# An adaLN-conditioned local-attention kernel: the prelude's loads, waits and conditioning rearranged

**Profile.** One profiled execution on the slowest core, in us unless ns is written; L12 is line 12 of the kernel. 1 busy time (PEld: TensorE's weight loads), 2 busy tenths in 40 slices (PEclk: granted clock), 3 DMA queues, 4 the chain that ended last, 5 costly groups with the idle time before them and its releaser, 6 DMA issues.

```text
span 2145.8 us, 96665 instructions
## 1 busy us (share of the span) xinstructions
PE 1975.3 (92%) x43413; PEld 1322.2 (62%) x43546; DVE 1571.2 (73%) x2521; ACT 1035.1 (48%) x1797; POOL 1243.8 (58%) x1531
## 2 busy tenths in 40 slices
PE   3899999999999999999999999999999888898896
PEld 1466666666666666666666676666666654455453
DVE  3788889888878888888888888887888523434243
ACT  1556566565656565656656565655565421111110
POOL 2877777776767777767767777767788400000000
PEclk8999999999999999999999999999999979999998
DMA  3010011101101101111010100101010100000000
GB/s 106 12 43 33 33 62 43 53 23 42 61 34 45 41 33 52 45 50 43 23 62 33 63 33 33 62 33 49 36 43 23 43 11 1 1 6 1 6 6 6
DMA packets 22651, 76.49 MB, mean 36 GB/s; under 512 B 3680, under 2 KB 5216, under 8 KB 21984
## 3 DMA queue, kind: packets, MB, share of 16 engines
q1 hardware_dynamic: 22240, 70.30, 8.8%
HBM read 18.91 MB, written 1.05 MB: 9 GB/s over the span
## 4 chain that ended last, share of the span: by engine, by line
PE 82%; DVE 6%; issue 5%; ACT 2%; DVEq 0%; POOL 0%; POOLq 0%; ACTq 0%
PE big L453 24%; PE big L505 14%; PE big L462 8%; PE low L519 8%; PE big L735 7%; PE big L481 6%; PE low L559 6%; PE low L569 3%; ACT gates L908 2%; DVE sq L1161 2%; DVE kept_part L1158 2%; PE big L475 2%; PE low L528 1%; PE low L534 1%; DVE new_part L1159 1%
## 5 line engine op out<-in xcount | busy, mean ns | idle before, releaser
L453 PE MATMUL big<-wqkv_s,x 128*128 128x512 f32 x1152 | 565.4, 620 | 19.7 <-issue 10.2
L337 POOL TENSOR_TENSOR rot<-rot 128x1024 f32<-128x1024 f32 x192 | 453.2, 2360 | 62.8 <-DVE rot L1011 62.5
L359 POOL TENSOR_TENSOR rot<-rot,rn 128x1024 f32<-128x1024 f32 x192 | 365.3, 1903 | 11.5 <-POOL rn L353 0.2
L505 PEld LDWEIGHTS big<-v,probT 32*32 32x32 f32 x24576 | 263.8, 104 | 164.3 <-issue 124.4
L505 PE MATMUL big<-v,probT 32*32 32x64 f32 x24576 | 310.5, 226 | 42.9 <-issue 38.8
L453 PEld LDWEIGHTS big<-wqkv_s,x 128*128 128x128 f32 x1152 | 207.4, 194 | 207.0 <-issue 181.7
L794 ACT ACTIVATE sq<-big 128x1024 f32<-128x1024 f32 x192 | 196.6, 1024 | 164.0 <-PE big L453 164.0
L1010 DVE TENSOR_TENSOR rot<-big,tab 128x1024 f32<-128x1024 f32 x192 | 233.0, 1213 | 43.8 <-ACT sq L794 35.1
L1020 DVE TENSOR_REDUCE ss<-sq 128x16 f32<-128x1024 f32 x192 | 229.7, 1215 | 18.1 <-ACT sq L794 16.7
L1011 DVE TENSOR_TENSOR rot<-big,tab 128x1024 f32<-128x1024 f32 x192 | 232.9, 1213 | 0.0
L735 PEld LDWEIGHTS big<-sq,cellh 128*128 128x128 f32 x1020 | 134.0, 190 | 159.6 <-DVE sq L1161 159.6
(11 more groups left out here) (127 smaller groups left out, 2822.9 us busy)
## 6 DMA issues: line engine op xcount, KB each, us to landing
kT<-kT SPq DMA_DIRECT2D x48, 512.0 KB, 3.5
v<-v SPq DMA_DIRECT2D x48, 512.0 KB, 3.4
wqkv_s<-wk SPq DMA_DIRECT2D x6, 512.0 KB, 3.5
wqkv_s<-wq SPq DMA_DIRECT2D x6, 512.0 KB, 3.5
wqkv_s<-wv SPq DMA_DIRECT2D x6, 512.0 KB, 3.9
wo_s<-wo SPq DMA_DIRECT2D x6, 512.0 KB, 3.5
w_s<-w SPq DMA_DIRECT2D x6, 341.0 KB, 3.3
w_s<-w SPq DMA_DIRECT2D x6, 192.0 KB, 3.6
```

The costliest lines, as they stand in the source:

```text
L337: pool.tensor_tensor(rot[:, buf, :], rot[:, buf, :], rot2[:, buf, :], ALU.add).then_inc(s["add_" + name], 1)
L359: pool.tensor_tensor(kv_order(rot[:, buf, :]), kv_order(rot[:, buf, :]), rn[:, t, :].unsqueeze(2).broadcast_to([P, HEADS, DH]), ALU.mult). ...
L453: mm = pe.matmul(big[:, slot, 512 * half:512 * half + 512], x[:, g, 2 * c + w].rearrange("p b i -> p (b i)"), wqkv_s[:, INNER * k + 512 * ...
L505: mm = pe.matmul(big[32 * row:32 * row + 32, slot, 256 * b + 64 * q:256 * b + 64 * q + 64], probT[32 * b:32 * b + 32, w, h % 2, h // 2, ha ...
```

**Old kernel.**

| quantity | value |
|---|---|
| device time, median of 3 runs | 2145.77 us (2144.8 to 2152.26) |
| profiled execution, its own time | 2147.56 us |
| its span in the trace | 2145.8 us |
| busy: PE, VectorE (DVE), ScalarE (ACT), GpSimd (POOL) | 92%, 73%, 48%, 58% |
| share of the chain that ended last: PE, DVE, issue | 82%, 6%, 5% |
| granted clock of TensorE, first slice of 40 | 0.8 |
| granted clock, 20 to 30 us, 30 to 40 us | 1.00, 0.66 |

**Computes.**

```python
def cond0(x, y, weight):                       # first stage, made by the prelude
    ys = y / sqrt(128)
    d = rsqrt(einsum('bi,io->bo', ys * ys, weight * weight) + 1e-8)
    return einsum('bsi,io->bso', x * ys[:, None, :], weight) * d[:, None, :]

def ffn0(x, ...):
    for i in range(6):
        x = attn_layer(shift_tokens(x), Wqkv[i], ...) + x     # 16 heads of 64, windows of 32
        x = ffn_layer(shift_tokens(x), ...) + x               # layer norm, W1, gelu, W2
    return x
...
# then a gated recurrent cell over time (weights 256 x 256, bias), and the quantised 128 x 128 projection
```

**Patch.**

- The 14 loads get semaphores by purpose, the input is loaded in two halves (sequences 0 to 3 and 4 to 7), and the condition and its weights are issued first. The K and Q weights of layer 0, the scales, the identity and the masks are issued by ScalarE instead of SyncE. The cell's loads come last.
- The condition multiplies the rows of the weights (`wb`, eight 128x128 matrices in the place of `v[0]`) and not the input. TensorE projects sequence by sequence, both halves of the features for each; the boundary token takes eight matmuls of one column in the place of one of eight columns. The squares of the condition and its weights are ScalarE's.
- The scaling out of PSUM goes by groups of four sequences, half on VectorE and half on ScalarE. TensorE's first projection waits for group 0's four alone.
- The nine operations on the cell's weights stand at the end of VectorE's iteration 0.
- GpSimd clears the small tiles first, and the block of `v[0]` once `wb` has been read.

```diff
-        xf = sb("xf", [P, B, T])
+        xfull = sb("xfull", [P, B, T + 1])
+        xf = xfull[:, :, 1:T + 1]
...
-        xm = v[0][:].rearrange("p w x -> p (w x)")[:, 0:B * (T + 1)].rearrange("p (b t) -> p b t", b=B)
+        wb = v[0][:].rearrange("p w x -> p (w x)")[:, 0:B * D].rearrange("p (b o) -> p b o", b=B)
...
-            for dst, src in ((xf[:], xT), (cnd[:, 0, :], condT), (wc_s[:], w_cond), (base_tab[:], tables),
-                             (mask_f[:], masks), (id_f[:], ident),
-                             (cellx[:], w_cell[0:P, :]), (cellh[:], w_cell[P:2 * P, :]),
-                             (cellb[:], b_cell), (bo_s[:], b_out),
-                             (wq_s[:], w_out.rearrange("o (k j) -> o k j", k=4)),
-                             (h0[:], condT), (small_s[:], smalls.rearrange("l p k -> p l k")),
-                             (sc_s[:].rearrange("p l k d -> p (l k d)"),
-                              scales.rearrange("l k d -> (l k d)").partition_broadcast(P))):
-                sp.dma_start(dst, src).then_inc(loaded, 16)
+            sp.dma_start(cnd[:, 0, :], condT).then_inc(ld_cond, 16)
+            sp.dma_start(wc_s[:], w_cond).then_inc(ld_cond, 16)
+            for g in range(NG):
+                sp.dma_start(xf[:, GB * g:GB * g + GB, :], xT[:, GB * g:GB * g + GB, :]).then_inc(ld_x[g], 16)
+            sp.dma_start(base_tab[:], tables).then_inc(ld_tab, 16)
+            sp.dma_start(small_s[:], smalls.rearrange("l p k -> p l k")).then_inc(ld_small, 16)
 
             def load_part(l, k, name):
                 sp.dma_start(wqkv_s[:, INNER * k:INNER * (k + 1)], (wq, wk, wv)[k][l]).then_inc(s_w[name], 16)
@@ -263,12 +271,14 @@
             def load_w2(l):
                 sp.dma_start(w2_s[:].rearrange("p k n -> p (k n)"), w2[l]).then_inc(s_w["w2"], 16)
 
-            load_part(0, 1, "K")
-            load_part(0, 0, "Q")
             load_part(0, 2, "V")
             load_wo(0)
             load_w1(0)
             load_w2(0)
+            for dst, src in ((cellx[:], w_cell[0:P, :]), (cellh[:], w_cell[P:2 * P, :]), (cellb[:], b_cell),
+                             (bo_s[:], b_out), (h0[:], condT),
+                             (wq_s[:], w_out.rearrange("o (k j) -> o k j", k=4))):
+                sp.dma_start(dst, src).then_inc(ld_cell, 16)
...
-            for g in range(NG):
-                pool.memset(kT[g][:, 0], 0.0)
-            pool.memset(v[1][:, 0, :], 0.0)
-            pool.memset(xm[:, :, 0], 0.0)
-            pool.memset(x1[:, :, 0], 0.0)
-            pool.memset(spread_w[:], 1.0 / D)
-            pool.memset(ones[:], 1.0)
+            pool.memset(consts[:, 2:3], 1e-8)
             pool.memset(warm[:], 1.0)
+            pool.memset(xfull[:, :, 0], 0.0)
             pool.memset(floor[:], 1e-24)
             pool.memset(consts[:, 3:4], -1e-24)
             pool.memset(consts[:, 4:5], float(2 ** 20 * 1e-24))
             pool.memset(three_halves[:], 1.5)
             pool.memset(consts[:, 0:1], float(9.5 * np.log(2.0)))
-            pool.memset(consts[:, 1:2], 1e-5)
-            pool.memset(consts[:, 2:3], 1e-8).then_inc(ready, 1)
+            pool.memset(consts[:, 1:2], 1e-5).then_inc(ready, 1)
+            for g in range(NG):
+                pool.memset(kT[g][:, 0], 0.0)
+            pool.memset(v[1][:, 0, :], 0.0)
+            pool.memset(x1[:, :, 0], 0.0)
+            pool.memset(spread_w[:], 1.0 / D)
+            pool.memset(ones[:], 1.0).then_inc(ready, 1)
...
-            pool.wait_ge(loaded, 16 * N_LOADS)
+            pool.wait_ge(ready, 2)
+            pool.wait_ge(ld_tab, 16 * 2)
             make_tables(0)
-            pool.wait_ge(ready, 2)
+
+            pool.wait_ge(mm_x, 2)
+            pool.memset(v[0][:, 0, :], 0.0).then_inc(ready, 1)
...
-            pe.wait_ge(dve_at, 5)
-            pe.matmul(low[:, 0, 0:B], wc2[:], cnd[:, 2, :], start=True, stop=True).then_inc(pe_at, 1)
-            pe.wait_ge(dve_at, 13)
+            pe.wait_ge(squared, 2)
+            pe.matmul(low[:, 0, 0:B], wc2[:], cnd[:, 2, :], start=True, stop=True).then_inc(mm_cond, 1)
             pe.wait_ge(ready, 1)
-            for half in range(2):
-                rows = slice(64 * half, 64 * half + 64)
-                for b in range(B):
-                    pe.matmul(big[rows, b // 4, 256 * (b % 4):256 * (b % 4) + 256], wc_s[:, rows],
-                              xm[:, b, 1 - half:1 - half + T], start=True, stop=True, skip_group_check=True)
-            pe.matmul(big[64:P, 2, 0:B], wc_s[:, 64:P], xm[:, :, T], start=True, stop=True,
-                      skip_group_check=True).then_inc(pe_at, 1)
+            for b in range(B):
+                if b % GB == 0:
+                    pe.wait_ge(ld_x[b // GB], 16)
+                pe.wait_ge(wb_ready, b + 1)
+                for half in range(2):
+                    mm = pe.matmul(big[64 * half:64 * half + 64, 2 * (b // 4), 256 * (b % 4):256 * (b % 4) + 256],
+                                   wb[:, b, 64 * half:64 * half + 64], xfull[:, b, 1 - half:1 - half + T],
+                                   start=True, stop=True, skip_group_check=True)
+                if b == GB - 1:
+                    mm.then_inc(mm_x, 1)
+            for b in range(B):
+                mm = pe.matmul(low[64:P, 1, b:b + 1], wb[:, b, 64:P], xfull[:, b, T:T + 1], start=True, stop=True,
+                               skip_group_check=True)
+            mm.then_inc(mm_x, 1)
...
-            pe.wait_ge(ready, 2)
+            pe.wait_ge(x_first[0], 4)
             for i in range(N + 3):
                 a, b, t, z = stages(i)
+                if i == 1:
+                    pe.wait_ge(masks_ready, 3)
+                    pe.wait_ge(ready, 3)
...
+                    if i == 0:
+                        pe.wait_ge(x_first[1], 5)
...
-            pe.wait_ge(dve_at, CELL_AT)
+            pe.wait_ge(cell_set, CELL_AT)
...
+            for k, name in ((1, "K"), (0, "Q")):
+                act.dma_start(wqkv_s[:, INNER * k:INNER * (k + 1)], (wq, wk)[k][0]).then_inc(s_w[name], 16)
+            act.dma_start(sc_s[:].rearrange("p l k d -> p (l k d)"),
+                          scales.rearrange("l k d -> (l k d)").partition_broadcast(P)).then_inc(ld_tab, 16)
+            act.dma_start(id_f[:], ident).then_inc(ld_id, 16)
+            act.dma_start(mask_f[:], masks).then_inc(ld_id, 16)
             load_set(LN_EXP_SET)
+            act.wait_ge(ld_cond, 16 * 2)
+            act.activation(cnd[:, 2, :], cnd[:, 0, :], ACT.Square,
+                           scale=float(np.float32(1.0) / np.sqrt(np.float32(D)))).then_inc(squared, 1)
+            act.activation(wc2[:], wc_s[:], ACT.Square).then_inc(squared, 1)
             act.wait_ge(ready, 1)
-            act.activation(warm[:, 1:2], warm[:, 0:1], ACT.Ln).then_inc(act_at, 1)
-
-            act.wait_ge(pe_at, 1)
+            act.wait_ge(mm_cond, 1)
             act.activation(cnd[:, 3, :], low[:, 0, 0:B], ACT.Ln, bias=consts[:, 2:3]).then_inc(act_at, 1)
-            act.wait_ge(act_at, 2)
+            act.wait_ge(act_at, 1)
             act.activation(cnd[:, 4, :], cnd[:, 3, :], ACT.Exp, scale=-0.5).then_inc(act_at, 1)
+
+            act.wait_ge(dve_at, 5)
+            for g in range(NG):
+                act.wait_ge(mm_x, g + 1)
+                for b in (GB * g + 2, GB * g + 3):
+                    act.activation(x[:, g, 0:NW, b % GB, :],
+                                   big[:, 2 * g, 256 * (b % 4):256 * (b % 4) + 256].rearrange("p (w i) -> p w i", i=W),
+                                   ACT.Copy, scale=cnd[:, 5, b:b + 1]).then_inc(x_first[g], 1)
...
-            dve.wait_ge(loaded, 16 * N_LOADS)
+            dve.wait_ge(ld_cond, 16 * 2)
             link(dve.tensor_scalar(cnd[:, 1, :], cnd[:, 0, :], float(np.float32(1.0) / np.sqrt(np.float32(D))),
                                    None, ALU.mult))
-            link(dve.tensor_tensor(cnd[:, 2, :], cnd[:, 1, :], cnd[:, 1, :], ALU.mult))
-            link(dve.tensor_tensor(wc2[:], wc_s[:], wc_s[:], ALU.mult))
-            link(dve.tensor_copy(id_b[:], id_f[:]))
-            link(dve.tensor_scalar(center_w[:], id_f[:], -1.0 / D, None, ALU.add))
             for b in range(B):
-                link(dve.tensor_scalar(xm[:, b, 1:T + 1], xf[:, b, :], cnd[:, 1, b:b + 1], None, ALU.mult))
-            for c in range(2):
-                dve.tensor_copy(mask[:, c], mask_f[:, c, :].unsqueeze(1).broadcast_to([P, HP, 2 * W]))
-            dve.wait_ge(ready, 1)
-
-            dve.wait_ge(act_at, 3)
+                dve.tensor_scalar(wb[:, b, :], wc_s[:], cnd[:, 1, b:b + 1], None, ALU.mult).then_inc(wb_ready, 1)
+            dve.wait_ge(act_at, 2)
             link(dve.tensor_scalar(cnd[:, 5, :], low[:, 0, 0:B], 1e-8, None, ALU.add))
             link(dve.tensor_tensor(cnd[:, 5, :], cnd[:, 5, :], cnd[:, 4, :], ALU.mult))
-            link(dve.scalar_tensor_tensor(cnd[:, 5, :], cnd[:, 5, :], -0.5, cnd[:, 4, :], ALU.mult, ALU.mult))
```

(76 more changed lines are left out.)

**Predicted.** The prediction took the kernel, where the change acts, as a serial prelude with the loop behind it only shifting. Its terms, 16.8 + 1.8 - 1.5 = 17.1 us off 2145.8 us, gave 2128.7 us, range 2123 to 2136 us.

**Effect.** Faster: a run takes 0.75% less time than it did.

The kernel after the change takes 2132.31 us (median, 2124.2 to 2147.22) against 2148.41 us for the kernel before in the same rounds: ratio 0.9925, with a 95% interval of 0.990 to 0.995. That is 16.1 us less. Repeated later on the chip of some of the experiments, the same two kernels gave 2141.97 and 2153.33 us, ratio 0.9952 (0.9932 to 0.9972), 11.4 us less. The kernel before has medians from 2144.58 to 2153.33 us in the rounds of this document, so only kernels of the same rounds are compared.

The account below looks back on a forecast made before the run.

Parts of the forecast that it names:

- the 0.5% to which the prediction gave 0.87: Whole kernel: faster than before by over 0.5%, chance 0.87; within 0.5% had 0.12, slower 0.01.
- The early start: Prelude: condition's work from about 5 us, projections from 7.3 us, loop's first projection near 18.3, not 35.1: 16.8 us gained.
- the landing of the input's first half: Prelude loads: the first half of the input was estimated to land at about 7 us.
- the 9.2 us of the input's projections: TensorE in the prelude: projections keep their earlier 9.2 us, from 7.3 to near 16.5 us.
- The overlap: Prelude: 3.2 us of scaling and 2.3 us for cell's weights leave the path; K projection about 2 us, 1.8 us gained.
- The term given back: VectorE ahead of iteration 1: cell's 2.3 us against 0.48 us idle; up to 1.8 us delay, 1.5 us in the sum.
- The strongest way to the other side: Loop does not merely shift: later first loads, lower granted clock and waits for VectorE lose most gain; about 2139 us.

**Why the prediction held in its total, and where its steps missed.**

The main cause is that the first projection of the loop starts at 17.8 and not at 35.1 us, 17.3 us earlier. With a single wait for all but the cell's loads put back, it came at 23.1 us, so 5.3 us are the split waits. (In total that kernel was 4.1 us faster than the one before, not clear of its interval of -0.2 to 8.4 us.) That kernel's trace, set beside the one before, gives the rest. Some 4.0 us come from the way from the condition's first operation to the first matmul of the input's projections (1.3 and not 5.3 us). Another 8.4 us (6.7 and not 15.1) lie between that matmul and the loop: 5.7 us from the scaling and the cell's weights, which left the path, and 3.4 us from shorter projections, less 0.6 us that the boundary token takes longer, each rounded. (The condition's work starts 0.4 us later in it, which makes 12.0.) The prediction forecast 18.3 us for that start. The time, 16.1 us less, lies in the range given, and on the small side of the 17.1 us forecast. In the repeat it was 11.4 us less. Taken off the 2145.8 us that the prediction started from, this is near the upper edge of its range, and it is 0.48%, just below the 0.5% to which the prediction gave 0.87.

"The lead" is how much earlier the same event of the loop comes in a trace than in the trace of the kernel before. A unit is one of the 48 pieces of the loop's work, and iteration 1 starts with the projections of unit 1.

- **The early start was right, with errors that cancelled, which was luck.** The prediction had the condition's work start at about 5 us instead of 14.7: it was 5.8. It had the input's projections run from 7.3 to 16.5 us and the boundary token's small matmuls to 18.3. The projections started 3.7 us later than that, took 3.3 us less, and the boundary token took 1.0 us and not 1.8: 17.8 us.
  - It sized the landing of the input's first half at about 7 us. It was 10.9 us, as the projections' start at 10.97 us shows: ScalarE had issued 1 MB of K and Q weights on a second queue, which landed in 3.8 and 4.8 us while the input's halves took 9.7 (median). With these weights behind the input on one queue the halves took 6.9 us and the projections started at 8.11 us. By the Trainium skill, page DMA: Bandwidth & Descriptors, section "Issuing engines are not separate DMA queues", transfers of several issuing engines run on the same 16 DMA engines and interleave; the trace agrees, with 9.7 against 6.9 us.
  - It kept the 9.2 us of the input's projections. They took 6.0 us, in part, it seems, since the new order alternates between the lower and the upper 64 columns: see the last section.
- **The overlap was right.** The scaling (3.2 us) and the cell's weights (2.1 us; the prediction's 2.3 held 0.2 us of the boundary token's scaling) left the path, and the K projection took 2.0 us at a granted clock of 1.00 in place of 3.8 (the clock of 30 to 40 us was 0.66 before). Together with the start this is a lead of 19.1 us at the K projection's squares, where the prediction's own terms give 18.6.
- **The term given back was mis-sized, and the sum had nothing for the clock in it.** The prediction took the cell's operations at their 2.3 us of before and had 1.5 us of them delay iteration 1. They took 6.0 us. Two of the nine waited for GpSimd's running operations (2.26 and 1.80 us for shapes of 0.23 us). A form with a second tensor in SBUF waited just so (2.25 and 2.01 us). With that tensor in PSUM none waited and the nine took 2.85 us. With the operations where GpSimd is idle they took 2.4 us.
  - TensorE's next transposes had to wait: it idled 6.4 us in place of 2.4, and the lead fell from 18.1 to 14.1 us. With the second tensor in PSUM it fell from 19.4 to 18.2 us there, and with the operations where GpSimd is idle it stayed at 17.2 to 17.3 us.
  - The clock was in the prediction's words for the other side, and not in its sum. Behind the 6.4 us of idle time the transposes ran at a granted clock of 0.50 and took 1.94 us; before, behind 2.4 us, they took 1.07 us at 1.00, and with the tensor in PSUM, behind 3.6 us, 1.06 us at 1.00. That is 0.9 us more, so the operations gave back 4.9 us.
  - The projection matmuls behind them took another 1.5 us more (6.75 against 5.27 us, at 0.54 against 0.70). In the repeat's trace they took 5.28 us, and with the tensor in PSUM 6.68 us, so this part does not belong to the cell's operations. What sets it is open.
  - Moved alone in the kernel before, the operations (5.5 us for eight) left it 4.0 us behind at the second K projection of unit 1, with the same clock of 0.50 in the transposes.
- **The strongest way to the other side** was said to be that two queues make the first loads land later, and that the fill falls into a lower clock and into waits for VectorE and loses most of the gain. All three came: the input landed 3.9 us later than estimated, the waits took 4.0 us and the clock 0.9 to 2.4. Together the last two took a quarter to a third of the lead.

The sum of what the first trace shows is 17.3 us from the first projection and 1.8 us from the K projection's clock. From these go 1.0 us up to unit 1's first projection (a set of transposes of Q took 1.86 us at 0.55 and not 1.04 at 1.00), 4.0 us of waiting, 0.9 and 1.5 us of the clock: 11.7 us, the measured lead at the second K projection of unit 1. In the repeat's trace, without the 1.5, it is 13.2 us. The 16.1 us between the first medians are more than either and the 11.4 us of the repeat are less. The intervals are 10.7 to 21.5 and 6.0 to 14.6 us, and both hold 12 and 14 us. What the change is worth within these stays open; the forecast of 17 us lies in the first interval alone and above what the traces bear.

**What to carry to other kernels.**

Let the first user wait for its own operands only, and issue these ahead of everything else on every queue: bulk loads on a second queue in front cost the input 2.8 us. Before work is moved from an idle prelude into a loop, look at what GpSimd does at the new place: a VectorE operation on SBUF alone was 0.23 us beside an idle GpSimd and up to 2.3 us beside a busy one, and 0.28 us beside a busy one with one operand in PSUM. Count an idle stretch of TensorE twice: 4.0 us more of it brought 0.9 us more of matmul time behind it at half the clock. Where a change is worth half a per cent and runs spread by as much, compare an event early in the loop between traces, since the totals could not tell 11 us from 17, and look at the clock ahead of it: two traces of one kernel agreed at 14.1 us and were 1.5 us apart one projection later.

**What the runs showed of the hardware beyond that.**

- **Two 64-column matmuls seem to overlap.** TensorE's weight loads for the input's projections, before and then after the change:

```profile
21.77 0.23 PEld L437 LDWEIGHTS big<-v,wc_s 128*64 128x64 f32 x1 [0.20 <-issue]
22.20 0.23 PEld L437 LDWEIGHTS big<-v,wc_s 128*64 128x64 f32 x1 [0.20 <-issue]
```

```profile
11.43 0.27 PEld L451 LDWEIGHTS big<-xfull,v 128*64 128x64 f32 x2 [0.16 <-issue]
11.85 0.27 PEld L451 LDWEIGHTS big<-xfull,v 128*64 128x64 f32 x2 [0.16 <-issue]
```

  Each of the 16 matmuls is two passes with a weight load each. Every 0.43 us one pass starts before and two after. Before, eight matmuls in a row write partitions 0 to 63; after, lower and upper half alternate. Later in the same stretch it is 0.19 us a pass before (19 in 3.60 us) and 0.11 after (8 in 0.85 us). No run changed this order alone, so that it is the cause is read from the two traces. All rows of this stretch show a granted clock of 1.00.
- **The pace doubles within this stretch** though the granted clock reads 1.00 throughout: before, 11 rows 0.43 us apart up to 25.19 us, then the 19 passes in 3.60 us. With the input earlier (one queue), 18 passes took 2.06 us from 10.69 us on, so that the 32 passes took 5.10 us in place of 6.03. No run isolated what starts it.
- **The copy of the masks was caught too.** With the input earlier, it fell beside GpSimd's table operations (15.25 to 16.92 us) and took 2.71 us (from 15.38) in place of 0.76.
- **The spread.** 13 runs of the kernel after the change lie between 2124.2 and 2147.22 us, 1.1%. The time goes, if loosely, with the mean granted clock of TensorE: 0.981 in the fastest, 0.973 in the slowest, 0.976 to 0.98 in the six others at or below 2132.31 us. So it does in each kernel measured here: the repeat's lie between 2130.74 us at 0.983 and 2147.51 us at 0.978, with 2147.13 us at 0.974. No run shows what sets the clock of a single execution.
